# Scores and softmax two batches ahead, and the projections of the next group three steps sooner

### What does this kernel compute?

```python
Q = split_heads(layernorm(x) @ Wq.T + bq)
K, V = split_heads(ctx @ Wk.T + bk), split_heads(ctx @ Wv.T + bv)
scores = einsum('bhsd,bhswd->bhsw', Q, K_window) / 4     # window of 16, masked
attn = softmax(scores)
x = x + tanh(g_xattn) * (merge(einsum('bhsw,bhswd->bhsd', attn, V_window)) @ Wo.T + bo)
logits = layernorm(x) @ w_g.T                            # 8 experts, top 2, capacity
x = x + tanh(g_ffn) * sum_top2(prob * (relu(xe @ c_fc)**2 @ c_proj))
```

### Which lines change?

Scores, exponentials and the mask move one batch ahead (r+2 and r+3 where they were r+1 and r+2). `prep` of a group of four is spread over other steps: V of the next group stays and moves to r % 4 == 0, while part 0, Q and K of the group after that come at r % 4 == 1, 2, 3; the copies, low parts, norms and loads that belong to them move along. VectorE's `heads_of_q` stands in steps 0 and 1 ahead of `take_o`; `low_q` and `low_k` stand at the end of steps 2 and 3, behind the residual. The first group's share of this is made ahead of the loop. No buffer is added, and no instruction of the steady state is added or left out except that `norm_out` is split in two calls. The two loads of `load_ahead` become `load_x` and `load_c`, issued in different steps. The diff, without the part on the loads:

```diff
@@ -385,8 +393,12 @@
             pool.tensor_scalar(gbo[:, :], gbo[:, :], gtanh[:, 0:1], None, ALU.mult).then_inc(init_pool, 1)
             pool.wait_ge(init_pool, 3)
             add_xb(0, 0)
+            low_part(0, 4, 0)
+            split_c(0, 4)
 
             def step(k, r):
+                if r % 4 == 0 and ahead(k, r):
+                    rstd_in(k, r + 8)
                 if valid(k, r, 2):
                     pool.wait_ge(st2_done, cnt(k, r - 2, 2))
                     pool.tensor_tensor(var_e2[:, :], mv2[:, 1:2], eps_t[:, 0:1], ALU.add).then_inc(var2_done, 1)
@@ -398,20 +410,19 @@
                     pool.tensor_tensor(mr2[:, :], mv2[:, 0:1], rstd2[:, :], ALU.mult).then_inc(mr2_done, 1)
                     pool.wait_ge(mr2_done, cnt(k, r - 2))
                     pool.tensor_tensor(shift2[:, :], zrow[:, 0:1], mr2[:, :], ALU.subtract).then_inc(shift2_done, 1)
-                if has_next(k, r):
-                    if r % 4 == 0:
-                        split_c(k, r + 4)
-                    if r % 4 == 2:
-
-                        if not isint(k) or r >= 4:
-                            pool.wait_ge(x1_done, cnt(k, r - 3))
-                        add_xb(k, r + 4)
-                if r % 4 in (0, 3) and has_next(k, r):
-                    low_part(k, r + 4, r % 4)
+                if r % 4 == 0 and has_next(k, r):
+                    low_part(k, r + 4, 3)
                 if r % 4 == 1 and ahead(k, r):
-                    rstd_in(k, r + 7)
+                    low_part(k, r + 7, 0)
+                if r % 4 == 2 and ahead(k, r):
+                    split_c(k, r + 6)
                 if valid(k, r, 0):
                     low_piece(k, r)
+                if r % 4 == 0 and has_next(k, r):
+
+                    if not isint(k) or r >= 4:
+                        pool.wait_ge(x1_done, cnt(k, r - 1))
+                    add_xb(k, r + 4)
 
             schedule(pool, step)
 
@@ -456,15 +467,16 @@
                     act.activation(vw[:, g, 1, 0], ps_g[:, :, :].rearrange("p a (b d) -> p (a b) d", d=D), ACT.Copy).then_inc(v_hi, 1)
                     keep_full(k, r, 3)
 
-            def norm_out(k, r):
+            def norm_out(k, r, batches):
 
                 g = (r // 4) % 2
                 act.wait_ge(shift_done, gcnt(k, r))
                 if not isint(k) or r >= 4:
                     act.wait_ge(xT_ps, gcnt(k, r - 4))
-                for b in range(GB):
+                for b in batches:
                     i = act.activation(xn[:, b], xg[:, g, b], ACT.Identity, bias=shift[:, b:b + 1], scale=rstd[:, b:b + 1])
-                i.then_inc(xn_done, 1)
+                if GB - 1 in batches:
+                    i.then_inc(xn_done, 1)
 
             def weights(k, r):
                 act.wait_ge(s_sub, cnt(k, r))
@@ -489,7 +501,7 @@
                 act.wait_ge(wp_step, cnt(k, r))
                 act.activation(wp_s[:, b, 0], wp_raw[:, b], ACT.Copy).then_inc(wp_hi, 1)
 
-            norm_out(0, 0)
+            norm_out(0, 0, range(GB))
             act.wait_ge(weights_in, 16 * 3)
             act.activation(w_hl[:, :, 0], w_raw[:, :], ACT.Copy, scale=WA).then_inc(init_act, 1)
             prep(0, 0, 0)
@@ -499,13 +511,21 @@
             prep(0, 0, 1)
             prep(0, 0, 2)
             prep(0, 0, 3)
-            norm_out(0, 4)
+            norm_out(0, 4, range(GB))
+            prep(0, 4, 0)
+            weights(0, 0)
+            ctx_hi(0, 4)
+            prep(0, 4, 1)
+            weights(0, 1)
+            prep(0, 4, 2)
 
             def step(k, r):
                 if valid(k, r, 0):
                     for h in range(2):
                         act.wait_ge(pT_ps, cnt(k, r, 2) - 1 + h)
                         act.activation(pT[:, 0, 4 * h:4 * h + 4], ps_p[:, h].rearrange("p (b n) -> p b n", n=P), ACT.Copy).then_inc(pT_hi, 1)
+                if r % 4 == 1 and ahead(k, r):
+                    norm_out(k, r + 7, (2, 3))
                 if valid(k, r, 1):
                     act.wait_ge(oT_ps, cnt(k, r - 1))
                     for half in range(2):
@@ -517,18 +537,19 @@
                     act.activation(x2T[:, :, :], ps_m[:, D:2 * D].rearrange("p (c n) -> p c n", c=DC), ACT.Copy).then_inc(x2T_done, 1)
                 if valid(k, r, 2):
                     norm2(k, r - 2)
+                if r % 4 == 2 and ahead(k, r):
+                    ctx_hi(k, r + 6)
+                if valid(k, r, -2):
+                    weights(k, r + 2)
                 if r % 4 == 0 and has_next(k, r):
-                    ctx_hi(k, r + 4)
-                if valid(k, r, -1):
-                    weights(k, r + 1)
-                if has_next(k, r):
-                    prep(k, r + 4, r % 4)
-                    if r % 4 == 3 and ahead(k, r):
-                        norm_out(k, r + 5)
+                    prep(k, r + 4, 3)
+                    if ahead(k, r):
+                        norm_out(k, r + 8, (0, 1))
+                elif r % 4 > 0 and ahead(k, r):
+                    prep(k, r + 8 - r % 4, r % 4 - 1)
                 if valid(k, r, 0):
                     high_piece(k, r)
 
-            weights(0, 0)
             schedule(act, step)
 
 
@@ -704,22 +726,28 @@
                     if not isint(k) or r >= 4:
                         pe.wait_ge(lg_done, cnt(k, r - 4))
                     turn_x2(k, r - 3)
-                if valid(k, r, -1):
-                    scores(k, r + 1)
-                if has_next(k, r):
-                    prep(k, r + 4, r % 4)
+                if valid(k, r, -2):
+                    scores(k, r + 2)
+                if r % 4 == 0 and has_next(k, r):
+                    prep(k, r + 4, 3)
+                elif r % 4 > 0 and ahead(k, r):
+                    prep(k, r + 8 - r % 4, r % 4 - 1)
                 if valid(k, r, 0):
                     heads_out(k, r)
                 if valid(k, r, 1):
                     project_o(k, r - 1)
                 if valid(k, r, 3):
                     route(k, r - 3)
-                if valid(k, r, -2):
-                    mask_scores(k, r + 2)
+                if valid(k, r, -3):
+                    mask_scores(k, r + 3)
 
             mask_scores(0, 0)
             scores(0, 0)
+            prep(0, 4, 1)
             mask_scores(0, 1)
+            scores(0, 1)
+            prep(0, 4, 2)
+            mask_scores(0, 2)
             schedule(pe, step)
 
 
@@ -896,33 +924,40 @@
                 if valid(k, r, 0):
                     low_p(k, r)
                     invert_sums(k, r)
-                if valid(k, r, -1):
-                    soft(k, r + 1)
-                if r % 4 == 1 and ahead(k, r):
-                    norm_in(k, r + 7, (2, 3))
-                    dve.wait_ge(dve_ln, gcnt(k, r + 7, 2) - 1)
-                    dve.wait_ge(shift_done, gcnt(k, r + 3))
-                if r % 4 == 2 and has_next(k, r):
+                if valid(k, r, -2):
+                    soft(k, r + 2)
+                if r % 4 == 0 and has_next(k, r):
                     heads_of_q(k, r + 4, (0, 1))
+                if r % 4 == 1 and has_next(k, r):
+                    heads_of_q(k, r + 3, (2, 3))
+                if r % 4 == 2 and ahead(k, r):
+                    norm_in(k, r + 10, (0, 1))
+                if r % 4 == 3 and ahead(k, r):
+                    norm_in(k, r + 9, (2, 3))
                 if valid(k, r, 0):
                     take_o(k, r)
-                if r % 4 == 1 and ahead(k, r):
-                    aggregate_in(k, r + 7)
-                if r % 4 == 1 and has_next(k, r):
-                    low_q(k, r + 4)
-                if r % 4 == 2 and has_next(k, r):
-                    low_k(k, r + 4)
-                    heads_of_q(k, r + 4, (2, 3))
                 if valid(k, r, 1):
                     residual(k, r - 1)
                 if valid(k, r, 3):
                     keep_logits(k, r - 3)
                 if valid(k, r, 1):
                     stats2(k, r - 1)
-                if r % 4 == 0 and ahead(k, r):
-                    norm_in(k, r + 8, (0, 1))
+                if r % 4 == 2 and ahead(k, r):
+                    low_q(k, r + 6)
+                if r % 4 == 3 and ahead(k, r):
+                    dve.wait_ge(dve_ln, gcnt(k, r + 9, 2) - 1)
+                    dve.wait_ge(shift_done, gcnt(k, r + 5))
+                    low_k(k, r + 5)
+                    aggregate_in(k, r + 9)
 
             soft(0, 0)
+            low_q(0, 4)
+            soft(0, 1)
+            low_k(0, 4)
+            norm_in(0, 8, range(GB))
+            dve.wait_ge(dve_ln, 5)
+            dve.wait_ge(shift_done, 2)
+            aggregate_in(0, 8)
             schedule(dve, step)
             dve.wait_ge(lg_done, B)
```

More of the change, by code:

```diff
@@ L279, in shift_v, with load_x @@
                     sp.dma_start(vw[QB:P, g, 0, part], vw[0:P - QB, g, 1, part]).then_inc(v_shift[g], 16)
-            def load_ahead(k, r):
+            def load_x(k, r):
                 g = (r // 4) % 2
@@ L288, in load_ahead, with load_c @@
```

(54 more changed lines are left out.)

### What does the profiler show before the change?

How to read it: one execution, slowest core, us unless ns; L and a number is a source line. 1 busy time by engine, 2 the same in 40 slices (tenths; PEclk the granted TensorE clock), 3 DMA queues, 4 the chain that set the end, 5 groups by cost and what they waited for, 6 DMA issues and landing times. The chain is left out here.

```text
span 1597.3 us, 49206 instructions
## 1 busy us (share of the span) xinstructions
PE 1403.9 (88%) x16250; PEld 1185.2 (74%) x16251; DVE 1095.7 (69%) x2254; ACT 926.4 (58%) x1686; POOL 761.7 (48%) x878
## 2 busy tenths in 40 slices
PE   3888888888888788669799999999999999999996
PEld 1566666666666566559688898888888889888885
DVE  4788888888888888769555555555555555555553
ACT  2566666667676767427455555555555555555553
POOL 2444444444454545227545454544545445454454
PEclk9899999999999999859899999999999999999998
DMA  3344344443444434500383332323233232232322
GB/s 130 100 118 120 114 119 117 118 117 117 117 121 118 117 117 122 150 10 0 134 280 60 48 49 43 51 46 48 46 46 50 46 49 47 45 49 46 49 46 40
DMA packets 94581, 134.16 MB, mean 84 GB/s; under 512 B 11056, under 2 KB 72656, under 8 KB 93456
## 3 DMA queue, kind: packets, MB, share of 16 engines
q1 hardware_dynamic: 67024, 94.86, 19.9%
q0 software_dynamic: 27456, 37.77, 14.7%
HBM read 73.61 MB, written 52.69 MB: 79 GB/s over the span
## 5 line engine op out<-in xcount | busy, mean ns | idle before, releaser
L1299 PE MATMUL pe_h<-xe_T,we_sb 128*128 128x256 f16 x3408 | 420.2, 273 | 12.4 <-issue 10.1
L1313 PE MATMUL pe_y<-we_sb,h_hl 128*128 x3408 | 418.2, 273 | 1.4 <-DVE h_hl L1367 1.4
L1364 DVE TENSOR_TENSOR sq_sb<-r_sb 128x512 f32<-128x512 f32 x284 | 195.9, 690 | 317.9 <-ACT r_sb L1259 310.2
L1299 PEld LDWEIGHTS pe_h<-xe_T,we_sb 128*128 x3408 | 332.5, 98 | 57.2 <-issue 18.0
L1313 PEld LDWEIGHTS pe_y<-we_sb,h_hl 128*128 128x128 f16 x3408 | 332.7, 98 | 40.2 <-issue 1.7
L1207 POOL DMA_INDIRECT rows_in<-xn_rows,idx_st x146 | 147.9, 1013 | 369.7 <-PE pe_x L1280 315.2
L1217 POOL DMA_INDIRECT out_rows<-y_sb,idx_st x142 | 246.2, 1734 | 46.8 <-issue 43.1
L1259 ACT ACTIVATE r_sb<-pe_h 128x512 f32<-128x512 f32 x284 | 167.6, 590 | 162.4 <-PE pe_h L1299 161.3
L1367 DVE TENSOR_TENSOR h_hl<-sq_sb,h_hl 128x512 f16<-128x512 f32 x284 | 196.6, 692 | 23.0 <-ACT h_hl L1263 3.6
L1263 ACT ACTIVATE h_hl<-r_sb 128x512 f16<-128x512 f32 x284 | 179.0, 630 | 21.2 <-ACT r_sb L1259 3.4
L1249 ACT ACTIVATE y_sb<-pe_y,p_st 128x256 f32<-128x256 f32 x142 | 67.2, 473 | 176.3 <-PE pe_y L1313 165.8
(11 more groups left out here) (151 smaller groups left out, 2250.5 us busy)
## 6 DMA issues: line engine op xcount, KB each, us to landing
wp_raw<-in_w SPq DMA_DIRECT2D x64, 256.0 KB, 4.2
w_split<-wp_s SPq DMA_DIRECT2D x64, 256.0 KB, 3.1
we_sb<-w_split SPq DMA_DIRECT2D x8, 2048.0 KB, 8.3
xg<-in_x SPq DMA_DIRECT2D x18, 512.0 KB, 5.9
cg<-in_ctxT SPq DMA_DIRECT2D x18, 512.0 KB, 6.7
out_rows<-x SPq DMA_DIRECT2D x64, 128.0 KB, 2.5
xn_rows<-xn SPq DMA_DIRECT2D x64, 128.0 KB, 1.7
vw<-vw SPq DMA_DIRECT2D x32, 192.0 KB, 2.7
```

Source lines behind the costliest of these rows:

```text
L1299: i = pe.matmul(ps_h[:, c % 2, half * MT:(half + 1) * MT], weights(v, w, ci * F + f * P, P), xT[:, b, a, ci], start=(ci == 0 and w == 0 an ...
L1313: i = pe.matmul(ps_y[:, b, s, 0:D], h_hl[:, c % HR, a, half * MT + s * P:half * MT + (s + 1) * P], weights(v, w, at, D), start=(c == 0 and ...
L1364: dve.tensor_tensor(sq_sb[:, c % 2], r_sb[:, c % 2], r_sb[:, c % 2], ALU.mult).then_inc(sq_done, 1)
```

### How fast was the old version?

| what | value |
|---|---|
| median of three runs | 1599.21 us |
| profiled execution, its own time | 1599.14 us |
| its span in the trace | 1597.3 us |
| granted TensorE clock over the span | 0.962 |
| busy over the span: TensorE matmul / VectorE / ScalarE / GpSimd | 88% / 69% / 58% / 48% |
| stretch 40 to 300 us: TensorE / VectorE busy | 216.38 / 221.24 of 260 us |
| stretch 800 to 1597 us (experts): TensorE / VectorE busy | 771.77 / 435.37 of 797 us |

### What was predicted before the run?

VectorE was taken to set the attention stage's pace. Gains of 5 and 8 us, 13 in 320, meant 24 over about 600 us of steady stage; less 7 ahead of the loop, net 17, so 1582 us, range 1565 to 1598.

### What happened to the run time?

The kernel now needs 1.8% more time.

The changed kernel took 1626.35 us (median of four, 1625.13 to 1630.04) against 1599.72 us: ratio 1.0175, 95% interval 1.0151 to 1.0198. It is slower by 27 us. The profiled execution took 1625.48 us, its span is 1623.7 us, and the granted TensorE clock over the span fell from 0.962 to 0.944.

A forecast was written before the change was run, and what follows sets the result against it.

The forecast's parts named there:

- Its first half: Attention stage: scores a batch earlier do little by themselves; the new spread of the extra work is what counts.
- the scores a batch earlier: Attention stage: little gain by itself, since exponentials do not appear in VectorE's three main waits.
- the new spread of projections and norms: Attention stage, away from the loop's turn: 40% of the remaining 20 us of VectorE's waits won, 8 us in 320.
- the loop's turn: Jump back to the loop's start: VectorE's low part of K and norm's aggregate fill its wait, 1.2 x 4 = 5 us gained.
- the stretch ahead of the loop: Before the loop: second group's chain of turn, Q and K, VectorE mostly waiting, partly returned later; costs 7 us.
- lighter last steps: End of the attention stage: returns part of the chain's cost ahead of the loop, counted within the 7 us.
- The way to the other side: Step 0: ScalarE's copy of turned weights 1.5 us late in 16 groups, 24 us, giving 1606; slower by over 0.3%: 0.12.

### Why was the prediction wrong?

The forecast was 1582 us, and the kernel took 1626 us. Its first half was right: the scores a batch earlier bring nothing, and the new spread of projections and norms shortens a quiet group of four steps (one without the jump back to the start of the loop body, and at full clock) from 38.4 to 36.6 us. That is 1.8 us a group where about 1.0 had been taken. What was added or taken off around it failed: the loop's turn, TensorE's clock, which stood in no term, and the stretch ahead of the loop.

**The main cause: at the loop's turn TensorE waits longer for its code, and then runs longer at half clock.** The prediction took the turn as a gain, 1.2 us each time: it let VectorE's low part of K fill most of VectorE's wait of 1.76 us there and took TensorE's own delay of 2.5 us as fixed. That step failed. The change also issues the context's load, 512 KB, with two transfers of 256 KB, in the last 2.4 us before TensorE reaches the end of the loop body. TensorE's wait for its next code rose from 2.2 to 2.6 us to between 3.7 and 4.5 us, since the packet of its code began 0.9 to 1.7 us after it had stopped instead of 0.6 to 0.7 us before; VectorE's wait rose with it, to 2.44 us at the turn shown. TensorE's clock fell to half for 10.2 us at four of the six turns (3.4 us at each in the kernel before), and there the 24 matmuls of the V projection, which the change moved to just that place, took 3.8 to 4.7 us instead of 2.79. The six steps behind the turns went from 49.6 to 71.4 us. Some 5 us of this is the V projection itself, since the same steps without a turn grew by 0.84 us each. Against quiet steps of the same kind in their own kernel, the steps on both sides of the six turns took 12 us more in the kernel before and 37 us more in the changed one: a loss of 25 us where a gain of 7 had been taken. That the packet holds TensorE's code is the author's reading; that it began later with 1 MB of data queued ahead of the turn, and the next matmul with it, is measured.

**The second place of the same kind** is one that the prediction did not look at, since TensorE does not bound the quiet steps. In the third step of each group the Q projection now waits 1.39 us for GpSimd's low part (the f16 remainder of the turned norms), and behind that wait the clock fell to 0.50 for 3.4 us in eight of 14 steps, 11.5 us instead of 9.86, 13.5 us in all. With the matmuls that don't need the low part put first, this wait is gone, no such step falls, and the kernel took 1602.1 us. With the context's load also moved behind the loop's turn it took 1587.1 us, 39 us less than the changed kernel and 0.76% less than the kernel before (ratio 0.9924, 0.9908 to 0.9941). So the clock and the wait at the turn, with the 6.4 us of shorter steps and the 6.2 us of a shorter start that come with the new order of the matmuls, are worth more than the whole slowdown; this is shown. With the load moved alone the median stayed at 1625.0 us, so that part by itself does not decide the outcome. Moved to the same late place in the kernel before, the load cost only 3 us (1601.8 us): it is dear only together with the transfers, and the projection, that the change puts beside the turn.

**The stretch ahead of the loop** was priced at 7 us net and cost 15. The first turned weights, with which the regular steps begin, came 20.9 us later, at 67.5 instead of 46.6 us, because the second group's chain (turn, low part, Q, K) runs there with TensorE waiting 4.10 us for GpSimd and with half the clock (0.51 over the 5.28 us of the Q matmuls). With most of the second group's Q and K matmuls left out, the first turned weights came 6.7 us sooner and the kernel took 1608.0 us; at most 1.8 us of those 6.7 came back later, and the rest of that kernel's gain is turns that happened to wait less and two slow steps fewer. The return expected from lighter last steps was small. The loop has a fixed number of passes, so it makes the turn, Q and K of a group that does not exist: TensorE executed 16282 matmuls instead of 16250, which is that group's 8, 12 and 12. The last steps, with the whole experts' stage, gave back 4.2 us, and steps 0 to 3 gave 1.5.

Together that is 25 us at the turns, 13.5 in the third steps and 15 at the start, less 25.6 us for 14 groups that became 1.8 us shorter: some 28 us, where 26.4 were measured between the two traces.

**The way to the other side** was foreseen as ScalarE's copy of the turned weights coming late behind step 0 of each group, with 1606 us. VectorE's wait for that copy did grow, from 16.7 to 25.7 us in 320, but not there: in the step behind step 0 it was 0.4 us, where it had been 0.2 to 0.5. At the four turns it was 9.6 us, and there ScalarE was itself waiting for TensorE (4.38 us in one case). The other 14.4 us are 1.8 us in each third step of a group, where ScalarE is busy and its copy begins 3.1 us behind TensorE's start. That wait is of the foreseen kind, but the kernel before had the same 1.8 us in step 0 of a group, and the 36.6 us of a quiet group contain it. It was not what made the kernel slower.

**Scores two ahead or one** make no difference to a quiet group (36.6 us either way), as forecast, but they do to the time: with the scores one ahead and the rest of the change kept, the kernel took 1613.1 us. The step before the Q projection is then 0.4 us longer, the wait ahead of Q at most 0.99 us instead of 1.39, and the Q projection ran at full clock in all 14 steps (2.75 to 2.76 us; two of the steps, of 10.0 us, had 3.4 us at 0.50 ahead of it), although TensorE's idle time in such a step, with the wait at its start, was 2.6 to 2.7 us in both kernels (in twelve of the 14 with the scores one ahead).

What stays open: why the kernel with the load moved alone had a clock of 0.956 in one execution and 0.939 to 0.947 in the others, and why the clock falls behind the 1.39 us in some third steps and holds in others that look the same. And the best of these kernels still reaches its first turned weights 15.5 us later than the kernel before; no run took the whole chain ahead of the loop away.

### What carries over to other kernels?

Before moving work across a loop's turn, look at what is queued to the DMA engines in the few microseconds ahead of it. Here, with 1 MB issued in the last 2.4 us, TensorE waited 3.7 to 4.5 us at the turn instead of 2.2 to 2.6, and with the load of 512 KB placed right behind the turn 2.5 to 3.1 us. An engine that doesn't bound a stage can still slow it: here a wait of TensorE that had grown from 0.44 to 1.39 us went with a clock of 0.50 for 3.4 us in eight of 14 steps, and the projection behind it took 4.41 to 4.44 us instead of 2.75. So price a new wait of TensorE by the projection behind it at half clock, and put the matmuls that need nothing late in front, which took these 14 steps from 151.5 to 131.5 us. Work made ahead of this pipeline was a serial chain at the start: the first turned weights came 20.9 us later, and steps 0 to 3 and the last ones gave back only 5.7 us, since the loop did not leave that work out there.

### What did the runs show of the hardware?

- TensorE's wait at a turn of the loop was 2.24 to 2.55 us with only a store of 192 KB issued 0.6 us (once 1.5 us) ahead, 2.5 to 3.1 us with 512 KB of weight pieces, 2.9 us with the 512 KB load alone 2.9 us ahead, and 3.7 to 4.5 us with 1 MB (2.3 to 2.9 us in four turns of one kernel, where the load's issue took 1.0 to 1.3 us).
- The packet of the queue `instruction` at a turn, read as TensorE's code, began 0.6 to 0.7 us before TensorE stopped in the kernel before, where the DMA share of the 2 us ahead was 0.03 to 0.13, and 0.9 to 1.7 us after it in the changed kernel, where it was 0.63 to 0.71, with 1 MB issued. From its beginning to the next matmul it was 2.9 to 3.2 us and 2.8 us.
- The same code gave steps of 9.86 and of 11.5 us by turns, with 1.39 us of idle time ahead of the Q projection in both. With 0.99 us at most, or none, the slow kind did not occur, though in the kernel with at most 0.99 us the idle time of the whole step was the same 2.6 to 2.7 us in twelve of 14. In the slow steps TensorE had two gaps over 1 us, of 1.2 to 1.3 us and of 1.39 us, and its clock was 0.50 for 3.4 us; the steps of 9.86 us had the same two gaps and a clock of 1.00.
- Issuing the context's load took SyncE 0.40 to 0.41 us at the six turns of the changed kernel and 0.9 to 1.3 us at those of the kernel with few matmuls ahead of the loop; there TensorE waited 4.0 and 4.2 us at the two turns with the shortest issue and 2.3 to 2.9 us at the other four.
